# Output product from rounded high and low parts, and a new order of TensorE's work in a step, in an attention and channel-mix kernel

**Profiler page.** One profiled execution on the slowest core, in us unless ns is written; L12 is line 12 of the kernel. 1 busy time (PEld: TensorE's weight loads), 2 busy tenths in 40 slices (PEclk: granted clock), 3 DMA queues, 4 the chain that ended last, 5 costly groups with the idle time before them and its releaser, 6 DMA issues.

```text
span 533.4 us, 16170 instructions
## 1 busy us (share of the span) xinstructions
PE 516.6 (97%) x4368; PEld 435.7 (82%) x4368; DVE 381.1 (71%) x2170; ACT 436.9 (82%) x1546; POOL 178.6 (33%) x365
## 2 busy tenths in 40 slices
PE   3899999999999999999999999999999999999996
PEld 2788888888888888888888888888888888888874
DVE  2867776876867867776876867867786776877772
ACT  3888888888878988888888878888887988978981
POOL 3242423324342332423324342332423323343221
PEclk9999999999999999999999999999999999999999
DMA  6000010000000000000000001001010000000000
GB/s 203 2 11 1 2 31 0 19 11 0 30 0 30 0 0 30 0 30 0 23 7 0 30 0 30 0 0 30 0 30 0 28 2 0 30 0 20 2 12 20
DMA packets 11455, 8.78 MB, mean 16 GB/s; under 512 B 1456, under 2 KB 11056, under 8 KB 11440
## 3 DMA queue, kind: packets, MB, share of 16 engines
q1 hardware_dynamic: 10864, 8.59, 5.4%
q10 hardware_dynamic: 576, 0.01, 0.1%
HBM read 6.50 MB, written 2.10 MB: 16 GB/s over the span
## 4 chain that ended last, share of the span: by engine, by line
PE 91%; ACT 3%; DVE 2%; issue 2%; DMA 1%; POOL 0%; SPq 0%; POOLq 0%; DVEq 0%; ACTq 0%
PE ps_side L333 27%; PE ps_head L388 17%; PE ps_attn L432 17%; PE ps_head L402 15%; PE ps_out L414 10%; PE ps_side L371 2%; ACT probs L507 1%; PE ps_side L375 1%; PE ps_side L372 1%; DMA wqkv<-qkv_w 1%; PE ps_side L347 1%; ACT qk L482 1%; DVE scores L558 1%; PE ps_out L452 0%; POOL probs L295 0%
## 5 line engine op out<-in xcount | busy, mean ns | idle before, releaser
L507 ACT ACTIVATE probs<-scores,neg_top 128x128 f32<-128x128 f32 (+1 forms) x512 | 229.7, 455 | 66.3 <-DVE neg_top L558 66.3
L295 POOL TENSOR_TENSOR probs<-probs,inv_total 128x128 f32<-128x128 f32 (+1 forms) x256 | 125.6, 512 | 312.4 <-DVE inv_total L568 312.4
L558 DVE CUSTOM_DVE_ANT_0 scores<-ps_head,mask 128x128 f32<-128x128 f32 (+1 forms) x512 | 153.0, 353 | 71.0 <-issue 71.0
L482 ACT ACTIVATE qk<-ps_side,bias 128x256 f32<-128x256 f32 x256 | 105.0, 461 | 2.9 <-PE ps_side L333 2.9
L402 PE MATMUL ps_head<-ident,probs 128*128 128x128 f32 x768 | 105.0, 272 | 0.8 <-POOL probs L295 0.5
L584 DVE COPY probsT<-ps_head 128x384 f32<-128x384 f32 x192 | 99.8, 547 | 6.7 <-PE ps_head L402 5.0
L388 PE MATMUL ps_head<-qk 64*128 64x256 f32 (+1 forms) x1024 | 101.4, 337 | 0.0
L507 ACT ACTIVATION_READ_ACCUMULATOR probs<-scores,neg_top 128x1 f32 x512 | 101.1, 198 | 0.0
L432 PE MATMUL ps_attn<-probsT,v 128*64 128x256 f32 (+1 forms) x1024 | 97.4, 332 | 0.0
L388 PEld LDWEIGHTS ps_head<-qk 64*128 64x128 f32 x1024 | 83.4, 187 | 16.6 <-issue 10.7
L432 PEld LDWEIGHTS ps_attn<-probsT,v 128*64 128x64 f32 x1024 | 63.4, 136 | 39.6 <-DVE probsT L584 15.3
(11 more groups left out here) (65 smaller groups left out, 687.1 us busy)
## 6 DMA issues: line engine op xcount, KB each, us to landing
x_in<-x SPq DMA_DIRECT2D x16, 128.0 KB, 2.2
x_res<-xT SPq DMA_DIRECT2D x16, 128.0 KB, 2.2
outT<-y SPq DMA_DIRECT2D x16, 128.0 KB, 1.8
wqkv<-qkv_w SPq DMA_DIRECT2D x2, 384.0 KB, 4.8
wqkv<-qkv_w SPq DMA_DIRECT2D x1, 768.0 KB, 7.1
wo<-out_w SPq DMA_DIRECT2D x1, 512.0 KB, 7.5
mix_wr<-w_r SPq DMA_DIRECT2D x1, 64.0 KB, 6.6
mix_wk<-w_k SPq DMA_DIRECT2D x1, 64.0 KB, 6.4
```

The source lines that it names most:

```text
L295: last = pool.tensor_tensor(block_probs, block_probs, inv_total[:, k, b:b + 1].to_broadcast([P, width]), ALU.mult)
L482: last = act.activation(qk[:, p, cols], out[:, cols], ACT.Identity, bias=bias[:, n, p:p + 1])
L507: last = act.activation(probs[:, s.t % 2, k, cols], scores[:, k, cols], ACT.Exp, bias=neg_top[:, k, b:b + 1], scale=-1.0, accum_out=total[ ...
L558: last = dve.tensor_tensor_reduce(scores[:, k, cols], ps_head[k][:, cols], mask[:, cols], -D ** -0.5, HIGHEST, ALU.add, ALU.min, neg_top[: ...
```

**Starting point.**

| | before |
|---|---|
| median of 3 runs | 534.93 us (534.83 to 535.2) |
| profiled execution, its own time | 535.16 us |
| span of the profile | 533.4 us |
| TensorE busy | 516.6 us (97%) |
| ScalarE busy | 436.9 us (82%) |
| VectorE busy | 381.1 us (71%) |
| GpSimd busy | 178.6 us (33%) |
| TensorE's share of the chain that ended last | 91% |
| mean granted TensorE clock | 0.999 of full speed |

**Task.**

```python
def reference(L0_attn_x, ...):
    def _L0_attn_ref(x, qkv_w, qkv_b, out_w, out_b):
        qkv = jnp.einsum('bse,ehd->bshd', x, qkv_w) + qkv_b
        q, k, v = jnp.split(qkv, 3, axis=-1)
        logits = jnp.einsum('bqhd,bkhd->bhqk', q, k)
        logits = logits / jnp.sqrt(jnp.asarray(q.shape[-1], logits.dtype))
        mask = jnp.tril(jnp.ones((q.shape[1], q.shape[1]), dtype=jnp.bool_))
        logits = jnp.where(mask, logits, _large_negative_number(logits.dtype))
        probs = jax.nn.softmax(logits, axis=-1)
        attn = jnp.einsum('bhqk,bkhd->bqhd', probs, v)
        return jnp.einsum('bqhd,hde->bqe', attn, out_w) + out_b
    def _L0_ffn_ref(x, W_r, W_k, W_v, mu_r, mu_k):
        x_prev = jnp.concatenate([jnp.zeros((B, 1, C), x.dtype), x[:, :-1, :]], axis=1)
        xr = mu_r * x + (1.0 - mu_r) * x_prev
        xk = mu_k * x + (1.0 - mu_k) * x_prev
        r = jax.nn.sigmoid(jnp.einsum('btc,dc->btd', xr, W_r))
        k_act = jnp.square(jax.nn.relu(jnp.einsum('btc,dc->btd', xk, W_k)))
        return r * jnp.einsum('btc,dc->btd', k_act, W_v)
    xn = _layernorm(x, axis=-1)
    return x + _L0_attn_ref(xn, ...) + _L0_ffn_ref(xn, ...)
```

**Patch.** The output product is computed from upper and lower parts of both `wo` and the attention result, in three rounded products in place of one float32 product. ScalarE writes the upper part of the attention result, VectorE the rest; the parts of `wo` are made once, by ScalarE and GpSimd. On TensorE the output product moves from behind the side jobs to between the second and third side job, and the transposes of the four heads stand together behind the third. On VectorE the new subtraction stands at the start of the step, ahead of the masking; the split of the normalised input moves there too (in t = 3), and the copy of head 0 moves behind the second reciprocal. On ScalarE the copy of head 1 and the third side job change places. The result `y` is made and stored in t = 2, and one step less is run at the end.

```diff
...
 GROUP = HEADS // STEPS
 GROUP_COLS = GROUP * D
 PAIRS_PER = GROUP // 2
-START, LAST = -4, 2 * STEPS - 1
+START, LAST = -4, 2 * STEPS - 2
 
 
 JOBS = ((("qk", 2), ("qk", 3), ("v", 0), ("v", 1)),
...
+        wo_parts = [sb("wo_hi", [P, PAIRS, E], F32R), sb("wo_lo", [P, PAIRS, E], F32R)]
...
         total = sb("total", [P, GROUP, QB])
         inv_total = sb("inv_total", [P, GROUP, QB])
         probsT = sb("probsT", [P, 2, GROUP, CAUSAL])
-        attnT = sb("attnT", [P, 2, PAIRS_PER, TOKENS])
+        attnT_hi = sb("attnT_hi", [P, 2, PAIRS_PER * TOKENS], F32R)
+        attnT_lo = sb("attnT_lo", [P, 2, PAIRS_PER * TOKENS], F32R)
 
         ps_head = [bank(f"ps_head{k}") for k in range(GROUP)]
         ps_attn = bank("ps_attn")
...
-        attnT_done = sem("attnT_done")
+        attnT_hi_done = sem("attnT_hi_done")
+        attnT_split = sem("attnT_split")
+        wo_hi_done = sem("wo_hi_done")
+        wo_split = sem("wo_split")
...
                     sync.dma_start(x_in[:], rows(s, 1)).then_inc(x_in_loaded, 16)
                 if s.number() == START:
                     load_weights()
-                if s.t == 3 and s.batch(-1):
+                if s.t == 2 and s.batch(-1):
                     wait(sync, y_done, s.count(1, 0))
                     sync.dma_start(outT[:, columns(s, -1)], y[:]).then_inc(y_free, 16)
-                if s.t == 3 and s.batch():
+                if s.t == 2 and s.batch():
 
                     sync.dma_start(x_res[:], xT[:, columns(s, 0)]).then_inc(x_res_loaded, 16)
 
...
                     pool.tensor_tensor(x_step[:], xnT[:, 1:], xnT[:, 0:TOKENS],
                                        ALU.subtract).then_inc(step_done, 1)
                 norm_head(s, 1)
+                if s.number() == 0:
+                    pool.wait_ge(wo_hi_done, 1)
+                    pool.tensor_tensor(wo_parts[1][:], wo[:], wo_parts[0][:].bitcast(F32),
+                                       ALU.subtract).then_inc(wo_split, 1)
 
             run(pool, step_work)
 
...
         def _(pe):
             pe.wait_ge(consts_ready, CONSTS)
 
-            def split_product(out, weights, acts):
+            def split_product(out, weights, acts, first=True, last=True):
                 parts = ((0, 0), (0, 1), (1, 0))
                 for n, (a, b) in enumerate(parts):
-                    mm = pe.matmul(out, weights[a], acts[b], start=(n == 0), stop=(n == len(parts) - 1))
+                    mm = pe.matmul(out, weights[a], acts[b], start=first and n == 0,
+                                   stop=last and n == len(parts) - 1)
                 return mm
 
             def side_work(s, i):
...
             def out_work(s):
                 u = s.back(3)
                 if u.batch():
-                    wait(pe, attnT_done, u.groups())
+                    wait(pe, attnT_split, u.groups())
+                    if u.number() is not None and u.number() == 0:
+                        pe.wait_ge(wo_split, 1)
                     if u.t == 0:
                         wait(pe, y_done, u.count(1, 0))
                         if u.number() == 0:
                             pe.wait_ge(bo_done, 1)
                     for j in range(PAIRS_PER):
-                        mm = pe.matmul(ps_out[:, 0:TOKENS], wo[:, PAIRS_PER * u.t + j, :], attnT[:, u.t % 2, j, :],
-                                       start=(u.t == 0 and j == 0), stop=(u.t == STEPS - 1 and j == PAIRS_PER - 1))
+                        pair = PAIRS_PER * u.t + j
+                        cols = slice(j * TOKENS, (j + 1) * TOKENS)
+                        mm = split_product(ps_out[:, 0:TOKENS], [w[:, pair, :] for w in wo_parts],
+                                           [a[:, u.t % 2, cols] for a in (attnT_hi, attnT_lo)],
+                                           first=pair == 0, last=pair == PAIRS - 1)
                     if u.t == STEPS - 1:
                         mm.then_inc(out_done, 1)
 
...
                     for k in (DVE_HEADS[-1], ACT_HEADS[-1]):
                         wait(pe, copied(k), u.copies(k))
                     wait(pe, v_ready, u.groups())
-                    wait(pe, attnT_done, u.back(1).groups())
+                    wait(pe, attnT_split, u.back(1).groups())
                     for j in range(PAIRS_PER):
                         first = j * TOKENS
                         for b, (queries, cols) in enumerate(((slice(first, first + TOKENS), slice(0, TOKENS)),
...
                         score_pair(s, j)
                 side_work(s, 0)
                 side_work(s, 1)
-                turn_head(s, 0)
-                turn_head(s, 1)
+                out_work(s)
                 side_work(s, 2)
-                turn_head(s, 2)
-                turn_head(s, 3)
+                for k in range(GROUP):
+                    turn_head(s, k)
                 side_work(s, 3)
                 if s.number() == 1:
                     pe.wait_ge(weights_in, 16 * WEIGHT_LOADS)
...
                         mm = pe.matmul(ps_out[:, 0:1], wo[:, p, :], bias[:, 2, p:p + 1],
                                        start=(p == 0), stop=(p == PAIRS - 1))
                     mm.then_inc(v_bias_done, 1)
-                out_work(s)
                 pv_work(s)
 
             run(pe, step_work)
...
                 u = s.back(3)
                 if u.batch():
                     wait(act, pv_done, u.groups())
-                    act.copy(attnT[:, u.t % 2, :, :], ps_attn[:]).then_inc(attnT_done, 1)
+                    act.copy(attnT_hi[:, u.t % 2, :], ps_attn[:]).then_inc(attnT_hi_done, 1)
                 exp_head(s, 0)
                 side_work(s, 0)
                 exp_head(s, 1)
                 side_work(s, 1)
                 exp_head(s, 2)
+                side_work(s, 2)
                 copy_head(s, 1)
-                side_work(s, 2)
                 exp_head(s, 3)
                 side_work(s, 3)
                 if s.number() == START:
...
                     act.wait_ge(small_in, 16 * SMALL_LOADS)
                 if s.number() == -1:
                     upper_weights(2)
+                if s.number() == 0:
+                    act.wait_ge(weights_in, 16 * WEIGHT_LOADS)
+                    act.copy(wo_parts[0][:], wo[:]).then_inc(wo_hi_done, 1)
 
             run(act, step_work)
 
...
                     wait(dve, turned, u.heads(k))
                     wait(dve, pv_done, u.back(2).groups())
                     dve.tensor_copy(probsT[:, u.t % 2, k, :], ps_head[k][:, 0:CAUSAL]).then_inc(probsT_dve, 1)
+
+            def split_attn(s):
+                u = s.back(3)
+                if u.batch():
+                    wait(dve, attnT_hi_done, u.groups())
+                    dve.tensor_tensor(attnT_lo[:, u.t % 2, :], ps_attn[:], attnT_hi[:, u.t % 2, :].bitcast(F32),
+                                      ALU.subtract).then_inc(attnT_split, 1)
 
             def mix_work(s):
                 if s.t == 0 and s.batch(-1):
...
                     for b in range(QB):
                         last = dve.bn_aggr(mean_var[:, b, :], stats[:, b, :])
                     last.then_inc(mean_done, 1)
-                if s.t == 3 and s.batch(-1):
+
+            def split_x(s):
+                if s.t == 3 and s.batch(1):
+                    wait(dve, xnT_hi_done, s.count(1, 2))
+                    dve.tensor_tensor(xnT_lo[:], xnT[:, 1:], xnT_hi[:].bitcast(F32),
+                                      ALU.subtract).then_inc(xnT_split, 1)
+
+            def late_work(s):
+                if s.t == 2 and s.batch(-1):
                     wait(dve, out_done, s.count(1, 0))
                     wait(dve, residue_done, s.count(1, 0))
                     wait(dve, y_free, s.count(16, 0))
                     dve.scalar_tensor_tensor(out=y[:], in0=ps_out[:, 0:TOKENS], scalar=bo_all[:, 0:1],
                                              in1=rest[:], op0=ALU.add, op1=ALU.add).then_inc(y_done, 1)
-
-            def late_work(s):
-                if s.t == 2 and s.batch(1):
-                    wait(dve, xnT_hi_done, s.count(1, 2))
-                    dve.tensor_tensor(xnT_lo[:], xnT[:, 1:], xnT_hi[:].bitcast(F32),
-                                      ALU.subtract).then_inc(xnT_split, 1)
                 if s.t == 3 and s.batch():
                     wait(dve, side_done["mix_v"], s.count(1, 1))
                     wait(dve, residue_done, s.count(1, 0))
...
 
             def step_work(s):
                 u = s.back(1)
-                top_head(s, 0)
                 invert_head(u, 3)
-                top_head(s, 1)
-                top_head(s, 2)
-                top_head(s, 3)
+                split_x(s)
+                split_attn(s)
+                for k in range(GROUP):
+                    top_head(s, k)
                 mix_work(s)
                 invert_head(s, 0)
-                copy_head(s, 0)
                 norm_head(s, 0)
                 invert_head(s, 1)
+                copy_head(s, 0)
                 copy_head(s, 2)
```

**Forecast.** ScalarE's loop was to become the bound in place of TensorE: 436.9 us busy, 90 us of gaps between copy and exponential and some 13 us of other waits sum to 540 us, range 523 to 549 us.

**Effect.** Slower: a run takes 1.1% more time than it did.

| | before | after |
|---|---|---|
| median | 535.07 us (534.83 to 535.76, 4 runs) | 540.99 us (540.43 to 542.34, 4 runs) |
| ratio to before, 95% interval | | 1.0114 (1.0096 to 1.0132) |
| span of the profile | 533.4 us | 540.5 us |
| TensorE busy | 516.6 us (97%) | 512.4 us (95%) |
| ScalarE busy | 436.9 us (82%) | 434.6 us (80%) |

A forecast was written before the change was run, and what follows sets the result against it.

The forecast's parts named there:

- ScalarE's loop: ScalarE's copy, VectorE's subtraction and masking, then ScalarE's exponential up to the next copy: 8.3 us against 7.86 us in this step.
- TensorE's gain: On TensorE, 0.3 to 0.4 us of a step, 20 to 25 us over 64 steps, turning into waiting.
- The subtraction: VectorE's subtraction of 512 columns of the attention result out of PSUM, ahead of the masking: estimated at 0.65 to 0.75 us.
- The gapless rest: ScalarE's work from the first exponential to the next copy, without a gap: 6.32 us.
- ScalarE's waiting for the masking: 64 gaps of 1.4 us between ScalarE's copy and exponential: 90 us, where they were 66.3 us.
- the rest of its idle time: ScalarE's start and other waits, outside the gaps between copy and exponential: some 13 us stay.
- the shortened TensorE row: TensorE's step with rounded output product and joined rows: 20 to 25 us less, alone giving about 512 us.
- 515 us: Strongest way to the other side: subtraction earlier or shorter, loop fits under TensorE's shortened step; time near 515 us; faster 0.25.
- The product: TensorE's output product of a step as six rounded products: 0.70 us or a little less, where it took 0.87 us.
- The order: Joining TensorE's separated rounded rows saves perhaps 0.1 to 0.2 us more of a step at the borders.
- VectorE's load: Follow-up rival: VectorE's added 44 us of subtractions cost wherever they stand, 536 to 543 us; no chance given.

**Why the prediction was right, and which terms were off.**

**The main cause.** The new order and the rounded products make TensorE's work shorter, but VectorE's subtraction was put ahead of the masking of the step's first head, and it needs ScalarE's copy of the attention result. ScalarE's next instruction after that copy is the exponential that needs the masking. So copy, subtraction, masking, exponential, the rest of ScalarE's gapless step and the next copy became one loop. In the step that lost most it takes 8.24 us where the step took 7.86 us; over the four steps of a batch it takes 32.21 us, where the batch took 31.93 us before and takes 30.73 us with TensorE's shortened row as the bound. The number that shows it: with the subtraction moved one place, behind the masking of head 0, and nothing else changed, the kernel took 520.68 us (ratio to before 0.9703) where the change took 540.99 us (1.0114).

**Point by point.** The prediction said that ScalarE's loop becomes the bound and TensorE's gain turns into waiting. It was so: two of the three rounded output products left out, 30 us of TensorE's work, moved the time only from 540.99 to 540.33 us (ratios to the kernel before 1.0114 and 1.0074). It said 540 us, and 540.99 us was measured.

The terms of its sum: the exponential was to start about 2.0 us after the copy, and started 1.91 us after it. The subtraction was put at 0.65 to 0.75 us and took 0.69, of which 0.62 passed before the next instruction started. The gapless rest was put at 6.32 us and was 6.33. Summed over the kernel, 90 us of ScalarE's waiting for the masking were forecast, and 85.1 us came (66.3 before); the rest of its idle time was put at 13 us and was 20.8 (the span of 540.5 less 434.6 busy and less 85.1; 4.9 of it is waiting for TensorE's attention product, which the sum had at nothing). These two misses, 5 us too much and 8 us too little, and 2 us less of busy time than assumed nearly cancelled. The sum is also one of a span, and the device time is 1.8 us longer (542.34 us for the profiled execution, whose span is 540.5 us), which it leaves out. So that the total came within 1 us is partly luck; that the loop binds is not.

**TensorE's side.** The prediction gave the shortened TensorE row a worth of 20 to 25 us, and named 515 us as the time if the loop did not bind. With the subtraction behind the masking the kernel took 520.68 us, 15.8 us under the kernel before on the same chip: the sign is right, the size was 4 to 9 us too large. It has two terms.

The product: about 0.17 us a step, 11 us in all. Six rounded products took 0.71 us where the two float32 products took 0.87 us, and that is 10 us over 64 steps. Against the new order with the float32 product 7.0 us came (527.66 and 520.68 us). The batches in the middle show the 10 us (31.35 against 30.73 us); the rest is lost at the kernel's two ends.

The order: 0.1 to 0.2 us a step, 6 to 13 us, because fewer borders between rounded and float32 work would be left. The new order with the float32 product alone gave 8.8 us (527.66 us, ratio 0.9836). The size fits, but the reason fails, and that is luck. In that kernel the output product is float32 and stands between two rounded side jobs, so no rounded rows are joined, and the gain is there all the same. And with the product rounded the side jobs beside it took no less (1.63 and 0.70 us both times). What shrank is the side job behind the transposes, in t = 0 from 0.95 to 0.71 us, and in each of the other steps by less; in the kernel before, in t = 0, it had started just as ScalarE emptied its bank.

The Trainium skill, "FP8 and Floating Point Precision", section "TensorE Precision Notes", gives a true float32 product four passes through the array. If a rounded product takes one pass, three of them would by that be, as an estimate, three quarters of 0.87 us, 0.65 us; the trace has 0.71 us, and the measurement decides.

**Not VectorE's load.** VectorE was busy 81% in the kernel after and 83% in the one that moved the subtraction, which is the faster. The order of TensorE's work was not to blame either: in the old order the same rounded parts took 554.99 us (ratio 1.0344) with the subtraction ahead of the masking, and 531.51 us (0.9911) with it and a reciprocal of 0.16 us behind it. Why the old order pays even more for the bad place, 13 us more than the new one, was read from its trace, not isolated: there VectorE waits for the split of the normalised input just ahead, so that the gap before the exponential reaches 1.69 us in t = 3, and TensorE's third side job waits for banks that ScalarE empties late (0.98 us in place of 0.79).

**What to carry to other kernels.**

An engine that is idle more than a quarter of the time can still be the wrong place for one more instruction. Ask of a new instruction which engine it waits for, and whether that engine's next instruction waits, through the queue behind it, for the new one; if so, add up the whole loop and compare it with the step of the bound engine, for every kind of step: here the loop made one step 0.38 us longer and another 0.21 us shorter. The cure is often to let the instruction that the other engine waits for go first: here one place was worth 20 us. And an engine busy at 95% need not be the bound: take some of its work away and see whether the time moves.

**What the runs showed of the hardware.**

Being busy and being the bound came apart further than expected. TensorE was busy 95% in the kernel after, and with 30 us of its work left out it was busy 484.6 us of 537.9, 90%, at nearly the same time. The Trainium skill, "Perfetto Trace Analysis", section "Identifying the Most-Contended Engine", names the engine of the highest occupancy as the most contended one, with the warning that for TensorE the matmul's busy share is no measure of how near the engine is to its limit. By either figure TensorE comes out first in the kernel after: 95% by its matmuls, and 82% by its weight loads, which the section names among the measures to use in their place, beside 81% for VectorE and 80% for ScalarE. Neither points at the loop through ScalarE and VectorE, which set the time.

The first rounded matmul after float32 work shows a longer slot than those behind it, but behind transposes without a wait it costs no time. From TensorE's timeline of the kernel after, as a step's first side job begins behind the scores, and further on in the same step around its transposes:

```profile
272.15 0.39 PE L342 MATMUL ps_side<-xnT_hi,wq_hi 128*128 128x256 f32 x1
272.38 0.28 PE L342 MATMUL ps_side<-xnT_lo,wq_hi 128*128 128x256 f32 x1
272.49 0.28 PE L342 MATMUL ps_side<-xnT_hi,wq_lo 128*128 128x256 f32 x1
...
273.56 0.28 PE L342 MATMUL ps_side<-xnT_hi,wk_lo 128*128 128x256 f32 x1
273.67 0.28 PE L342 MATMUL ps_out<-attnT_hi,wo_hi 128*128 128x256 f32 x1
...
275.40 1.48 PE L412 MATMUL ps_head<-ident,probs 128*128 128x128 f32 x12
276.63 0.36 PE L342 MATMUL ps_side<-wv_hi,xnT_hi 128*128 128x256 f32 x1
276.83 0.28 PE L342 MATMUL ps_side<-wv_lo,xnT_hi 128*128 128x256 f32 x1
276.94 0.28 PE L342 MATMUL ps_side<-wv_hi,xnT_lo 128*128 128x256 f32 x1
```

Behind the scores it is 0.23 us from the first start to the second, and 0.11 us from the second to the third. Behind the transposes the first slot is 0.20 us too. But the twelve transposes take 1.31 us where TensorE does not wait, 0.109 us each, and twelve of those and one rounded slot of 0.12 us make 1.43 us, which is just the time from 275.40 to 276.83. The first rounded matmul starts early by as much as its slot is longer. Where TensorE has waited first, nothing hides the longer slot: in the kernel before, with the fourth side job waiting 0.13 us for its bank, it cost 0.10 us. So the slot of one instruction at a border is not its price; the pieces on both sides have to be added up. Behind the scores the whole piece of twelve is longer, 1.61 us on the chain where twelve slots of 0.118 us are 1.41 us; whether these 0.2 us belong to the scores or to the border the runs don't show.
